# Fourth attention stage: clearing, gathers and combination of the first quads put in another order

**Trace summary.** One profiled execution on the slowest core, in us unless ns is written; L12 is line 12 of the kernel. 1 busy time (PEld: TensorE's weight loads), 2 busy tenths in 40 slices (PEclk: granted clock), 3 DMA queues, 4 the chain that ended last, 5 costly groups with the idle time before them and its releaser, 6 DMA issues. The chain is left out here.

```text
span 1955.5 us, 59010 instructions
## 1 busy us (share of the span) xinstructions
PE 1613.4 (83%) x22633; PEld 1130.2 (58%) x22633; DVE 1281.9 (66%) x5688; ACT 747.3 (38%) x1177; POOL 536.0 (27%) x704
## 2 busy tenths in 40 slices
PE   4999959998997999878999756579638989589995
PEld 2666624554555667655666544457415666467774
DVE  2556527787877998973565555569825776658863
ACT  2444413332324666553444222224213444244441
POOL 2111022211101333332221144410245451324433
PEclk9899958998998999985999766789857999789997
DMA  7200000000000000010000000035400000000000
GB/s 205 77 3 3 3 1 8 9 9 11 13 8 17 21 21 21 21 38 1 3 3 3 2 26 26 15 102 151 119 22 25 11 14 3 2 2 8 13 13 17
DMA packets 66733, 52.17 MB, mean 27 GB/s; under 512 B 6603, under 2 KB 59243, under 8 KB 66339
## 3 DMA queue, kind: packets, MB, share of 16 engines
q1 hardware_dynamic: 61219, 41.27, 7.5%
q0 software_dynamic: 4096, 6.86, 1.2%
q10 hardware_dynamic: 1152, 0.39, 0.1%
HBM read 33.26 MB, written 16.78 MB: 26 GB/s over the span
## 5 line engine op out<-in xcount | busy, mean ns | idle before, releaser
L1196 DVE TENSOR_REDUCE nm<-ps 128x8 f32<-128x616 f32 (+1 forms) x256 | 230.8, 902 | 246.4 <-PE ps L1889 239.8
L882 ACT ACTIVATE pt<-ps 77x2048 f32<-77x2048 f32 (+1 forms) x128 | 239.9, 1874 | 268.4 <-PE ps L1911 268.4
L1889 PE MATMUL ps<-arena 32*128 32x308 f32 (+1 forms) x1024 | 240.2, 548 | 27.5 <-DVE nm L1196 27.3
L1489 DVE MATCH_REPLACE8 arena<-top,arena 128x77 f32<-128x77 f32 x1024 | 214.7, 223 | 0.0
L1908 PE MATMUL ps<-arena 32*77 32x128 f32 (+1 forms) x4096 | 196.0, 309 | 16.2 <-ACT mT L795 16.2
L1908 PEld LDWEIGHTS ps<-arena 32*77 32x77 f32 (+1 forms) x4096 | 141.9, 170 | 62.8 <-ACT mT L795 34.5
L1212 DVE RECIPROCAL rcd<-ps 128x128 f32<-128x128 f32 x128 | 122.2, 955 | 53.0 <-PE ps L1925 50.7
L1491 DVE MAX8 top<-arena 128x8 f32<-128x77 f32 x1024 | 156.6, 223 | 0.1
L1925 PEld LDWEIGHTS ps<-pt,arena 77*32 77x32 f32 (+1 forms) x4096 | 107.9, 113 | 73.2 <-issue 72.3
L1925 PE MATMUL ps<-pt,arena 77*32 77x128 f32 (+1 forms) x4096 | 143.9, 283 | 6.9 <-DVE arena L1216 6.9
L1925 PE MATMUL ps<-pt,onesx 77*32 77x128 f32 (+1 forms) x4096 | 142.9, 282 | 0.0
(11 more groups left out here) (268 smaller groups left out, 3164.1 us busy)
## 6 DMA issues: line engine op xcount, KB each, us to landing
arena<-aw_in SPq DMA_DIRECT2D x32, 308.0 KB, 3.0
to_experts<-zrow SPq DMA_DIRECT2D x1, 5120.0 KB, 26.8
arena<-to_experts SPq DMA_DIRECT2D x16, 320.0 KB, 3.2
of_experts<-arena SPq DMA_DIRECT2D x16, 320.0 KB, 2.7
arena<-ctx_in SPq DMA_DIRECT2D x2, 1232.0 KB
x_out<-x SPq DMA_DIRECT2D x8, 256.0 KB, 2.3
arena<-w_gate_in SPq DMA_DIRECT2D x16, 88.0 KB, 2.1
arena<-w_up_in SPq DMA_DIRECT2D x16, 88.0 KB, 2.1
```

The costliest lines, as they stand in the source:

```text
L882: act.activation(pt2[0:keys, u % 2, :], ps[0:keys, 0:GROUPS, :].rearrange("k b n -> k (b n)"), ACT.Exp, scale=8.0 ** -0.5).then_inc(exp_do ...
L1196: dve.tensor_reduce(nm[:, u, half * 2 * PER:(half + 1) * 2 * PER].rearrange("q (b h) -> q b h", b=2), ps[:, GROUPS:GROUPS + 2, 0:PER * key ...
L1489: last = dve.match_replace(dst[:, i, :], top8[:, i, :], src[:, i, :], SEEN)
L1889: last = pe.matmul(ps[:, GROUPS + b, 0:PER * keys], qt[par][rows(j), u * S:(u + 1) * S], of_keys(par)[rows(j), u].rearrange("c i k -> c (i ...
```

**Starting point.**

- Median of 3 runs: 1951.7 us (1947.8 to 1954.19)
- The profiled execution, its own time: 1957.33 us
- Its span in the profile: 1955.5 us
- Mean granted TensorE clock: 0.874
- Busy: PE / DVE / ACT / POOL: 83% / 66% / 38% / 27%
- Indirect gathers (line 581), each on GpSimd: 1009 ns, x64
- Combining instructions (line 1513), x64: first at 1420.3 us, last at 1617.8 us

**Computes.**

```python
# _L1_ffn_ref, its end: every token takes the outputs of its two experts
expert_outputs = jax.vmap(_mlp)(expert_inputs, w_gate, w_up, w_down)
gathered = expert_outputs[idx_flat, pos_c] * (vals_flat * within)[:, None]
output_tokens = gathered.reshape(N, K, d).sum(axis=1)
return x + _mlp(x, sw_gate, sw_up, sw_down) + output_tokens.reshape(b, s, d)
...
# the layer behind it
x = x + _L2_xattn_ref(_layernorm(x, axis=-1), ctx_1024, ctx_1024, ...)   # 16 heads of 8
x = x + _L2_ffn_ref(_layernorm(x, axis=-1), ...)
```

**Change tried.** Three things. The clearing of `picked` is issued when the last expert matmul is done, ahead of the waits for the expert outputs' stores. GpSimd's gathers of quad 1 are split: the first four before the normalisation of quad 0, the other four behind that normalisation and its context copy. In VectorE's body of quad 0 alone (`late = 2`), the combination of quad 2 stands in units 2 and 3 instead of 0 and 1, and the statistics of quad 2 in unit 3 behind the second half's maxima instead of unit 2.

```diff
--- before.py
+++ after.py
@@ -568,16 +568,17 @@
                     rstd_steps("L1a", g + 1, 0)
                 scatter(g, par)
 
-            def gather(g, par):
+            def gather(g, par, which=range(2 * U)):
 
                 p = "L2x"
-                if not isinstance(g, int) or g > 1:
-                    wait_apart(pool, combined.at(p, g, -2), pool_passed)
-                else:
-                    pool.wait_ge(picked_zeroed, 1)
-                pool.tensor_copy(places[:, par, :], places_all[:, bass.ds(g * 2 * U, 2 * U)]).then_inc(places_kept.sem, 1)
-                wait_apart(pool, places_kept.at(p, g, 1), pool_passed)
-                for i in range(2 * U):
+                if 0 in which:
+                    if not isinstance(g, int) or g > 1:
+                        wait_apart(pool, combined.at(p, g, -2), pool_passed)
+                    else:
+                        pool.wait_ge(picked_zeroed, 1)
+                    pool.tensor_copy(places[:, par, :], places_all[:, bass.ds(g * 2 * U, 2 * U)]).then_inc(places_kept.sem, 1)
+                    wait_apart(pool, places_kept.at(p, g, 1), pool_passed)
+                for i in which:
                     pool.indirect_dma_start(picked[:, par, i, :], None, of_experts,
                                             bass.IndirectOffsetOnAxis(ap=places[:, par, i:i + 1], axis=0),
                                             bounds_check=E1 * CAP - 1, oob_is_err=False).then_inc(gathered[par], 16)
@@ -649,9 +650,11 @@
 
                 if picks:
                     gather(0, 0)
-                    gather(1, 1)
+                    gather(1, 1, range(0, U))
                 tiled_norm(p, 0)
                 tiled_context(p, 0)
+                if picks:
+                    gather(1, 1, range(U, 2 * U))
                 tiled_norm(p, 1)
                 tiled_values(p, 0, 0)
                 tiled_context(p, 1)
@@ -736,10 +739,11 @@
                 if p != "L0x":
                     phase_start(pool, p)
                 if p == "L2x":
+                    pool.wait_ge(*y_ps.at("L1b", 0, 2 * E1))
+                    pool.memset(picked, 0.0).then_inc(picked_zeroed, 1)
                     pool.wait_ge(*places_kept.all("L1a", QUADS - 1))
                     for i in (0, 1):
                         pool.wait_ge(ye_stored[i], 16 * E1 // 2)
-                    pool.memset(picked, 0.0).then_inc(picked_zeroed, 1)
                     tiled_stage(p)
                 elif p in TILED:
                     tiled_stage(p)
@@ -1247,17 +1251,17 @@
                 def body(g, par, more, behind, further=True):
                     picks = top_keys(g, par, RING_EARLY) if p == "L0s" else iter(())
                     n = 2 if p == "L0s" else 0
+                    late = 2 if p == "L2x" and isinstance(g, int) and g == 0 else 0
                     for u in range(U):
                         nxt = (g, u + 1) if u + 1 < U else (g + 1, 0) if more else None
                         if nxt:
                             half_maxima(*nxt, 0)
                         if more and further:
-                            if p == "L2x" and u < 2:
-                                if u == 0:
-                                    combine(g + 2, par, 0, range(U))
-                                else:
-                                    combine(g + 2, par, 1, range(2, U))
-                            if u == (2 if p == "L2x" else 0):
+                            if p == "L2x" and u == late:
+                                combine(g + 2, par, 0, range(U))
+                            if p == "L2x" and u == late + 1:
+                                combine(g + 2, par, 1, range(2, U))
+                            if u == (2 if p == "L2x" else 0) and not late:
                                 stats(g + 2, 0)
                             if p == "L0s" and u == 2:
                                 stats(g + 2, 1)
@@ -1267,8 +1271,10 @@
                         if nxt:
                             half_maxima(*nxt, 1)
                             pad(*nxt)
-                        if more and further and p == "L2x" and u == 0:
+                        if more and further and p == "L2x" and u == late:
                             combine(g + 2, par, 1, range(0, 2))
+                        if late and u == 3:
+                            stats(g + 2, 0)
                         if behind and at["o"] == (u, 1):
                             end_begin(g - 1)
                         if more and at["v"] == (u, 1):
```

**Outcome.** The edit saved 1.0% of the run time.

| | before | after |
|---|---|---|
| Median | 1949.75 us (4 runs, 1946.11 to 1954.19) | 1929.62 us (4 runs, 1924.47 to 1936.96) |
| Ratio, 95% interval | | 0.990 (0.9864 to 0.9935) |
| The profiled execution, its own time | 1957.33 us | 1936.96 us |
| Its span in the profile | 1955.5 us | 1935.1 us |
| Mean granted TensorE clock | 0.874 | 0.883 |

The four runs of before are the three known ahead of the prediction and one more, 1946.11 us. By its interval the ratio stands for anything from 13 to 27 us.

The account below looks back on a forecast made before the run. The prediction saw no engine full at the fourth attention stage's start, only a chain of waits. Gains of 6.5 + 15 - 1 = 20.5 us took 1951.7 to 1931.2 us; predicted 1931, 8 in 10 between 1925 and 1940.

Parts of the forecast that it names:

- first term: Start of the fourth attention stage: with early clear and split gathers, quad 0's normalisation starts 6.5 us sooner.
- second term: Unit 1 of quad 0: maxima no longer queue behind quad 2's combination, so TensorE's 15.05 us wait goes.
- the deduction: Quad 2's statistics, now in unit 3, leave its transposes about no slack; with the longer VectorE queue, 1 us off.
- way to end slower: TensorE's clock staying or dropping low for another 45 us of work: about 1954 us; chance of slower 0.02.

**Why the prediction was right.**

The forecast was 20.5 us less, in two terms, and 20 us less was measured. Its two mechanisms are what happened; the first term was 1.7 us too large, and the granted clock moved the second in the profiled execution.

That the two totals agree to half a microsecond is luck. The ratio, 0.990 (0.9864 to 0.9935), allows 13 to 27 us, and in the profiled executions the changed stage became 17.3 us shorter, 4.6 us of them in a stretch where the profile of before was slow and the change has no part.

**The main cause is the place of one combination in VectorE's order.** Before, VectorE met the combination of quad 2 between the first and the second half of the maxima of quad 0's unit 1, idled 17.49 us for gathers whose first GpSimd issued only 5.6 us after that wait began, and TensorE stood 15.05 us, because its next scores wait for the second half. The prediction said that two units later the gathers would have landed, so that the 15 us would go and almost nothing come back. With that move alone the kernel took 1932.49 us against 1946.61, ratio 0.9933 (0.9908 to 0.9958), 13 us by the ratio; TensorE's longest wait for the maxima fell from 15.1 us to 1.0. That VectorE still waited 2.69 us for the gathers did not matter much, as TensorE had other work queued at that point: its own waits for the maxima were 1.0 us at most. With the combination put back in unit 0 and the rest of the change kept, the wait was 15.3 us again and the ratio 0.9972 (0.9946 to 0.9998). So the wait follows the combination's place, whatever the start does. These are VectorE's last maxima ahead of the wait and GpSimd's first gather of quad 2, in the kernel before:

```profile
1452.32 0.77 DVE L1196 TENSOR_REDUCE nm<-ps 128x8 f32<-128x616 f32 x1
...
1458.66 1.13 POOL L581 DMA_INDIRECT arena<-of_experts,places  x1 [0.86 <-POOL places L578]
```

**The earlier start: right in kind, too large.** The prediction took 6.5 us off the start: GpSimd's clear of 1.8 us moved under the last store, and half of quad 1's gathers behind quad 0's normalisation, which would then wait for the statistics alone. It measured 4.8 us (first transposes after 26.73 us of wait instead of 31.51). The step that failed is that the statistics would come 1.8 us sooner because the gathers start 1.8 us sooner. Measured from the last expert matmul the gathers started 1.8 us sooner and the statistics ended 0.4 us sooner, as the last gathers landed late: VectorE's combination began 3.62 us after GpSimd had finished issuing, before 2.38. (GpSimd then took up the statistics 0.2 us after they ended, which the prediction had not counted either.) What held the gathers was the load of the context for the last stage, 1232 KB, which the DMA engines move in the same microseconds. SyncE issues it when VectorE's top-key work ends, 7.3 us after the last expert matmul in the kernel after and 7.5 before, so earlier gathers only lie deeper in it. The prediction kept the old distance of 2.4 us as if it were a constant. With that load held back until quad 0 was done, the distance was 1.75 us and the wait 24.81 us, 6.7 us less than before the change. The three kernels whose gathers started as late as before had distances of 2.0, 2.4 and 2.5 us, the two that started them early beside the load 3.62 us each. The DMA share shows the collision. In these rows (start:end, length, busy times, clock, DMA share, GB/s) the last of quad 0's gathers is issued until 1417.88 us in the kernel before, where the load is about to end:

```profile
1416.00:1418.00 2.00, 0.00 (x0) 0.00 (x0) 0.00 (x0) 0.00 (x0) 1.70 (x3) 0.50 0.92 211
1418.00:1420.00 2.00, 0.00 (x0) 0.00 (x0) 0.00 (x0) 0.00 (x0) 1.10 (x2) 0.50 0.27 69
```

In the kernel after it is issued until 1413.02 us, in the thick of it:

```profile
1408.00:1410.00 2.00, 0.00 (x0) 0.00 (x0) 0.00 (x0) 0.00 (x0) 1.57 (x2) 0.50 0.89 234
1412.00:1414.00 2.00, 0.00 (x0) 0.00 (x0) 0.00 (x0) 0.00 (x0) 1.19 (x2) 0.50 0.91 206
1414.00:1416.00 2.00, 0.00 (x0) 0.00 (x0) 0.00 (x0) 0.00 (x0) 1.62 (x2) 0.50 0.46 120
1416.00:1418.00 2.00, 0.00 (x0) 0.00 (x0) 1.21 (x5) 0.00 (x0) 1.40 (x2) 0.50 0.14 39
```

The combination starts at 1416.64, after the share has fallen. With the load held back the same view has 0.16 where the last gather is issued:

```profile
1404.00:1406.00 2.00, 0.00 (x0) 0.00 (x0) 0.00 (x0) 0.00 (x0) 1.60 (x3) 0.50 0.16 43
```

With the split gathers alone the start was 4.4 us earlier; the early clear added 0.4 us. The Trainium skill, page "DMA: Bandwidth & Descriptors", section "Queues, rings and completion order", says that each DMA engine takes packets in turn from all queue rows that have work for it; the held load agrees, as the landing came 1.9 us sooner without it, but it does not tell the DMA engines from anything else that the two transfers share.

**The second term** was 15 us for TensorE's wait, less 1 us because the late statistics of quad 2 would leave its transposes no slack. With the late combination alone, and with the whole change and the context load held back, the stretch from quad 1's transposes to quad 2's was 13.9 us shorter than before, 1.1 us short of the whole 15.05. The size of the deduction fits, its reason does not: the transposes of quad 2 began without a wait in both kernels and in the kernel after. Here they are with the late combination alone:

```profile
1479.61 0.66 PE L1691 MATMUL ps<-ident,xn 128*128 128x128 f32 x4
```

What came back there were 0.6 us of waits for VectorE's maxima and 0.5 us of longer matmuls.

In the profiled execution of the kernel after, that stretch was only 9.5 us shorter. TensorE ran it at a mean granted clock of 0.61, against 0.74 in the two kernels just named, and needed 35.05 us for work that took 29.93 and 29.94 there; the stretch took 36.92 us instead of 32.47. The prediction's way to end slower was a clock that stays low for 45 us more; a small piece of it came about in this execution and cost 4.5 us.

**What stays open**: why the granted clock rose about 6 us after quad 1's transposes with the late combination alone and with the load held back, and only about 29 us after them in the kernel after, with the same TensorE instructions in this stretch. Each kernel has one profile, so no run here tells whether that is the kernel or the execution. Here are the first group of four score matmuls at full clock with the late combination alone, and in the kernel after (at half clock such a group took 1.40 us in both):

```profile
1453.84 0.74 PE L1891 MATMUL ps<-arena 32*128 32x308 f32 x4
```

```profile
1479.45 0.79 PE L1895 MATMUL ps<-arena 32*128 32x308 f32 x4
```

Quad 1's transposes were at 1447.14 and 1448.51. The Trainium skill, page "TensorE: Matmul & The Clock Gate", section "What's actually happening", says that the throttled state is the default and that activity releases it. In the two executions with a clock of 0.74 it rose with TensorE at work, which agrees; the profile after fits poorly, as TensorE was busy 35.05 of 36.92 us there and the clock stayed at its lower level for the first 28 us, and the measurement stands.

**What to carry to other kernels.**

An in-order engine that feeds the bottleneck should meet a transfer's consumer only when the transfer has landed: read how long it idled there (17.5 us) and who stood behind it (15 us), then see whether the consumer can stand later in the stream; here an earlier transfer alone left the wait at 15.3 us. Price an earlier DMA by what else is in flight at its new time; its landing distance belongs to that moment and is not a constant. A step that is moved off the chain is worth its length only if the next thing in the chain is ready that much earlier: of 1.8 us of clearing 0.4 arrived. Before one profile is compared with another, check a stretch that neither kernel changes: here such stretches differed by 4.6 us in the stage and by up to 14 us ahead of it.

**What the runs showed of the hardware.**

- An indirect gather of 128 rows of 512 bytes occupies GpSimd 1.0 us, and the next starts 1.30 us after it: eight of them, and their copy of the list, 11.3 us. That is what makes the order of GpSimd's stream matter here.
- With a 1232 KB load in flight the last of eight 64 KB gathers was used 3.62 us after GpSimd had issued it, and 1.75 us after with the load held back. In three kernels in which the last gather was issued as the load ended it was 2.0 to 2.5 us.
- Some 500 matmul instructions, the same in three kernels, kept TensorE busy 29.9 us at a mean granted clock of 0.74 in two profiles and 35.05 us at 0.61 in the third. Whole times of one kernel (early clear and split gathers alone) fell into groups of 1932 to 1936 us at 0.885 to 0.887 and 1945 to 1949 us at 0.877 to 0.880.
